# Two images in the tail of a convolution and attention kernel: side by side, or image 0 ahead

## The diff under test

The loops over both images become functions of one image, and each engine calls them in a new order. TensorE now finishes image 0's convolution before it starts image 1's own taps, and does image 0's queries, keys, values and scores between these taps; image 0's transposes, sums and result then stand between image 1's steps. ScalarE and VectorE follow the same order. The joined taps of an image wait for that image's three copies of py2 alone. The six products of zeros between the scores and the transposes are left out.

```diff
--- before.py
+++ after.py
@@ -605,24 +605,37 @@
             for b in range(B):
                 act.wait_ge(low_dve, b + 1)
                 act.activation(attn[:, b], fine(b), ACT.Exp, bias=low[:, b:b + 1], scale=-1.0, accum_out=esum[:, b:b + 1]).then_inc(exp2_act, 1)
-            for b in range(B):
+            def joined_weights(b):
                 act.wait_ge(gw_pe, b + 1)
                 act.copy(gw[:, b], PB[0:KX * C4, 4 * b + 1, 0:KX * C]).then_inc(gw_act, 1)
-            for b in range(B):
+
+            def last_relu(b):
                 act.wait_ge(fus_pe, b + 1)
                 act.activation(x5[:, b], PB[:, 4 * b + 2, 0:PX], ACT.Relu, bias=bn(bn_bias, 5), scale=bn(bn_scale, 5)).then_inc(x5_act, 1)
 
-
-            for b in range(B):
+            def last_queries(b):
                 act.wait_ge(qk3_pe, b + 1)
                 act.activation(q_s[:, b], PB[:, 4 * b, 0:PX], ACT.Identity, bias=q_bias, scale=float(C) ** -0.5).then_inc(q3_act, 1)
-            for b in range(B):
+
+            def last_exps(b):
                 act.wait_ge(low3_dve, b + 1)
                 for h in range(2):
                     act.activation(pix[:, b, h], PB[:, 4 * b + 1, PX * h:PX * h + PX], ACT.Exp, bias=low3[:, b, h:h + 1], accum_out=sum4[:, b, h:h + 1]).then_inc(exp3_act, 1)
-            for b in range(B):
+
+            def last_turn(b):
                 act.wait_ge(turn3_pe, b + 1)
                 act.copy(pix_t[:, b, 0], PB[:, 4 * b + 3, 0:PX]).then_inc(pt_act, 1)
+
+            joined_weights(0)
+            last_relu(0)
+            joined_weights(1)
+            last_queries(0)
+            last_exps(0)
+            last_relu(1)
+            last_turn(0)
+            last_queries(1)
+            last_exps(1)
+            last_turn(1)
 
 
         @block.vector
@@ -900,26 +913,41 @@
                 dve.tensor_scalar(attn[:, b], attn[:, b], erec[:, b:b + 1], col("gamma"), ALU.mult, ALU.mult).then_inc(attn_dve, 1)
 
 
-            for b in range(B):
+            def last_keys(b):
                 dve.wait_ge(qk3_pe, b + 1)
                 dve.tensor_scalar(k_s[:, b], PB[:, 4 * b + 2, 0:PX], col("bk"), None, ALU.add).then_inc(k3_dve, 1)
                 dve.wait_ge(vw_pe, b + 1)
                 dve.tensor_copy(vw[:, b].rearrange("p h c -> p (h c)"), PB[:, 4 * b + 3, 0:2 * C]).then_inc(vw_dve, 1)
-            for b in range(B):
+
+            def last_maximum(b):
                 dve.wait_ge(score3_pe, b + 1)
                 dve.tensor_reduce(low3[:, b], PB[:, 4 * b + 1].rearrange("p (h n) -> p h n", h=2), AX.X, ALU.max, negate=True).then_inc(low3_dve, 1)
-            for b in range(B):
+
+            def last_probabilities(b):
                 dve.wait_ge(exp3_act, 2 * b + 2)
                 own.link(dve.reciprocal(rec4[:, b], sum4[:, b]))
                 for h in range(2):
                     dve.tensor_scalar(pix[:, b, h], pix[:, b, h], rec4[:, b, h:h + 1], None, ALU.mult).then_inc(pix_dve, 1)
-            for b in range(B):
+
+            def last_turn(b):
                 dve.wait_ge(turn3_pe, b + 1)
                 dve.tensor_copy(pix_t[:, b, 1], PB[:, 4 * b, 0:PX]).then_inc(pt_dve, 1)
-            dve.wait_ge(wvo_act, 2)
-            for b in range(B):
+
+            def last_sum(b):
+                dve.wait_ge(wvo_act, 2)
                 dve.wait_ge(out3_pe, b + 1)
                 dve.scalar_tensor_tensor(result[:, b], PB[:, 4 * b + 2, 0:PX], o_bias, x5[:, b], ALU.add, ALU.add).then_inc(res_dve, 1)
+
+            last_keys(0)
+            last_maximum(0)
+            last_probabilities(0)
+            last_turn(0)
+            last_keys(1)
+            last_maximum(1)
+            last_sum(0)
+            last_probabilities(1)
+            last_turn(1)
+            last_sum(1)
 
 
         @block.tensor
@@ -1260,31 +1288,25 @@
                 for h in range(2):
                     ins = mm(energy(b), tx[:, b, h, 0:C2], tx[:, b, h, C2:TXW], start=h == 0, stop=h == 1)
                 ins.then_inc(energy_pe, 1)
-            pe.wait_ge(x4p_pool, 1)
-            own_taps(0, range(0, 2))
-            for b in range(B):
+            def fine_energy(b):
                 pe.wait_ge(eout_dve if b == 0 else eout_act, 1)
                 mm(fine(b), e_out[:, b, 0:C], e_out[:, b, C:EW], start=True, stop=True).then_inc(fine_pe, 1)
-            own_taps(0, range(2, 6))
-            for b in range(B):
+
+            def joined_weights(b):
                 pe.wait_ge(attn_dve, b + 1)
                 for s in range(KX):
                     ins = mm(PB[C4 * s:C4 * s + C4, 4 * b + 1, 0:KX * C], attn[:, b], fus[:, s::KX], start=True, stop=True, tile_position=(0, C4 * s), skip_group_check=True)
                 ins.then_inc(gw_pe, 1)
-            own_taps(0, range(6, 9))
-            pe.wait_ge(x4p_pool, B)
-            own_taps(1, range(0, 9))
-            pe.wait_ge(py2_pool, KX * B)
-            for b in range(B):
+
+            def joined_taps(b):
+                pe.wait_ge(py2_pool, KX * b + KX)
                 pe.wait_ge(gw_act, b + 1)
                 for dy in range(KX):
                     src = py2[:, b, 2 + PW * dy:2 + PW * dy + H * PW].rearrange("p (y x) -> p y x", x=PW)[:, :, 0:W]
                     ins = mm(PB[:, 4 * b + 2, 0:PX], gw[:, b, C * dy:C * dy + C], src, start=False, stop=dy == KX - 1, skip_group_check=True)
                 ins.then_inc(fus_pe, 1)
 
-
-            pe.wait_ge(wvo_act, 2)
-            for b in range(B):
+            def last_products(b):
                 pe.wait_ge(x5_act, b + 1)
                 for k in range(2):
                     ins = mm(PB[:, 4 * b + 2 * k, 0:PX], l3[:, C * k:C * k + C], x5[:, b], start=True, stop=True)
@@ -1292,26 +1314,52 @@
                 for h in range(2):
                     ins = mm(PB[:, 4 * b + 3, C * h:C * h + C], x5[:, b, C * h:C * h + C], wvo[:, :], start=True, stop=True)
                 ins.then_inc(vw_pe, 1)
-            for b in range(B):
+
+            def last_scores(b):
                 pe.wait_ge(q3_act, b + 1)
                 pe.wait_ge(k3_dve, b + 1)
                 for h in range(2):
                     ins = mm(PB[:, 4 * b + 1, PX * h:PX * h + PX], q_s[:, b, C * h:C * h + C], k_s[:, b], start=True, stop=True)
                 ins.then_inc(score3_pe, 1)
-            keep_warm(2, 6)
-            for b in range(B):
+
+            def last_turns(b):
                 pe.wait_ge(vw_dve, b + 1)
                 for h in range(2):
                     pe.wait_ge(pix_dve, 2 * b + h + 1)
                     for k in range(2):
                         ins = pe.transpose(PB[:, 4 * b + 3 * (1 - k), C * h:C * h + C], pix[:, b, h, C * k:C * k + C], ident)
                 ins.then_inc(turn3_pe, 1)
-            for b in range(B):
+
+            def last_sums(b):
                 pe.wait_ge(pt_act, b + 1)
                 pe.wait_ge(pt_dve, b + 1)
                 for h in range(2):
                     ins = mm(PB[:, 4 * b + 2, 0:PX], vw[:, b, h], pix_t[:, b, h], start=h == 0, stop=h == 1)
                 ins.then_inc(out3_pe, 1)
+
+            pe.wait_ge(x4p_pool, 1)
+            own_taps(0, range(0, 2))
+            fine_energy(0)
+            fine_energy(1)
+            own_taps(0, range(2, 6))
+            joined_weights(0)
+            own_taps(0, range(6, 9))
+            joined_taps(0)
+            joined_weights(1)
+            pe.wait_ge(x4p_pool, B)
+            own_taps(1, range(0, 2))
+            pe.wait_ge(wvo_act, 2)
+            last_products(0)
+            own_taps(1, range(2, 5))
+            last_scores(0)
+            own_taps(1, range(5, 9))
+            joined_taps(1)
+            last_turns(0)
+            last_products(1)
+            last_scores(1)
+            last_sums(0)
+            last_turns(1)
+            last_sums(1)
 
 
 # ---- launch: eight cores, two images each; the host lays the inputs out ----
```

## The computation

```python
    def _L2_conv_ref(...):
        ...
        attention = jax.nn.softmax(energy_new, axis=-1)
        out = jnp.einsum('bcd,bdn->bcn', attention, pq2)
        out = out.reshape(B, C, H, W)
        out = gamma[0] * out + x
        out = jax.lax.conv_general_dilated(out, fus_w, window_strides=(1, 1), padding=((1, 1), (1, 1)), dimension_numbers=('NCHW', 'OIHW', 'NCHW'))
        out = out + fus_b[None, :, None, None]
        out = jax.nn.relu(_bn(out, bn3_g, bn3_b, bn3_m, bn3_v))
        return out

    def _L3_conv_ref(x, Wq, bq, Wk, bk, Wv, bv, Wo, bo):
        ...
        scores = jnp.einsum('bci,bcj->bij', qf, kf) * C ** (-0.5)
        attn = jax.nn.softmax(scores, axis=2)
        out = jnp.einsum('bcj,bij->bci', vf, attn).reshape(B, C, H, W)
        out = _conv1x1(out, Wo, bo)
        return x + out
    ...
    x = _L2_conv_ref(x, ...)
    x = _L3_conv_ref(x, ...)
    return x
```

## Where the time went without the edit

| | before |
|---|---|
| median of 3 runs | 175.95 us (175.01 to 176.41) |
| the profiled execution | 175.32 us |
| its span on the slowest core (core 7) | 173.3 us |
| spans of the 8 cores | 170.1 to 173.3 us |
| TensorE busy | 157.9 us (91%) |
| VectorE busy | 122.3 us (71%) |
| ScalarE busy | 99.3 us (57%) |

### Profiler output for the unedited kernel

One profiled execution on the slowest core, in us unless ns is written; L12 is line 12 of the kernel. 1 busy time (PEld: TensorE's weight loads), 2 busy tenths in 40 slices (PEclk: granted clock), 3 DMA queues, 4 the chain that ended last, 5 costly groups with the idle time before them and its releaser, 6 DMA issues.

```text
span 173.3 us, 3294 instructions; the slowest of 8 cores (170.1 to 173.3 us)
## 1 busy us (share of the span) xinstructions
PE 157.9 (91%) x1306; PEld 101.9 (59%) x1306; DVE 122.3 (71%) x306; ACT 99.3 (57%) x210; POOL 19.5 (11%) x41
## 2 busy tenths in 40 slices
PE   6796989899489999999999998899999988999983
PEld 2474757455469788865555543355554536768942
DVE  0974359998959997965279996599999972300482
ACT  2854357946013324344269995799999956320350
POOL 3639000320500020000000000000000001500000
PEclk9999699999969999999999999999999999999999
DMA  5514388400000000000000000000000000000001
GB/s 142 110 18 57 100 215 247 171 0 6 4 0 0 0 0 0 4 0 0 4 2 0 0 4 0 0 0 4 2 0 4 0 0 2 0 4 0 0 0 61
DMA packets 2851, 5.01 MB, mean 29 GB/s; under 512 B 1426, under 2 KB 2132, under 8 KB 2708
## 3 DMA queue, kind: packets, MB, share of 16 engines
q1 hardware_dynamic: 2064, 4.24, 8.7%
q10 hardware_dynamic: 772, 0.56, 1.5%
HBM read 4.48 MB, written 0.32 MB: 28 GB/s over the span
## 4 chain that ended last, share of the span: by engine, by line
PE 70%; DVE 15%; ACT 5%; DMA 4%; issue 3%; ACTq 1%; DVEq 0%
PE PB L1131 18%; PE PB L1122 14%; PE PB L1098 7%; PE PB L1240 5%; PE PB L994 4%; DVE conv L773 3%; PE PB L943 3%; DMA bias_rows<-postab 2%; DMA early_pack<-in_early 2%; PE PB L1110 2%; DVE prob L743 2%; DVE x2p L763 2%; PE PB L1092 2%; PE PB L1163 2%; PE PB L1282 1%
## 5 line engine op out<-in xcount | busy, mean ns | idle before, releaser
L836 DVE TENSOR_SCALAR prob<-t,adder_pack 128x512 f32<-128x512 f32 (+1 forms) x86 | 33.0, 470 | 0.1
L1131 PE MATMUL PB<-products,adder_pack 128*32 128x512 f32 x104 | 30.6, 604 | 0.4 <-ACT products L551 0.4
L1131 PE MATMUL PB<-prob,adder_pack 128*32 128x512 f32 x152 | 30.6, 597 | 0.0
L551 ACT ACTIVATE products<-PB,n3a 128x512 f32<-128x512 f32 x52 | 30.2, 896 | 0.5 <-DVE t L876 0.5
L1122 PE MATMUL PB<-prob,adder_pack 128*32 128x512 f32 (+1 forms) x110 | 20.7, 561 | 0.0
L1122 PE MATMUL PB<-products,adder_pack 128*32 128x512 f32 (+1 forms) x66 | 19.2, 554 | 0.0
L551 ACT ACTIVATE products<-t2p,n2a 128x512 f32<-128x512 f32 x27 | 16.8, 714 | 2.7 <-DVE t2p L867 2.7
L836 DVE TENSOR_SCALAR prob<-t2p,adder_pack 128x512 f32<-128x512 f32 x45 | 17.9, 490 | 0.1
L1098 PE MATMUL PB<-x2p,ffw 128*128 128x256 f32 x72 | 17.1, 382 | 0.0
L1131 PEld LDWEIGHTS PB<-prob,adder_pack 128*32 128x32 f32 x152 | 13.1, 108 | 5.7 <-DVE prob L836 1.4
L932 PE MATMUL PB<-zeros 128*128 128x512 bf16 x47 | 13.6, 421 | 1.3 <-POOL zeros L357 1.3
(11 more groups left out here) (262 smaller groups left out, 262.9 us busy)
## 6 DMA issues: line engine op xcount, KB each, us to landing
ffw<-in_dw SPq DMA_DIRECT2D x1, 1152.0 KB, 11.8
late_pack<-in_late SPq DMA_DIRECT2D x1, 864.0 KB, 14.4
ffn_pack<-in_ffn SPq DMA_DIRECT2D x1, 594.0 KB, 5.4
adder_pack<-in_adder SPq DMA_DIRECT2D x1, 407.5 KB, 12.6
attn_pack<-in_attn SPq DMA_DIRECT2D x1, 386.0 KB, 7.1
bias_rows<-in_mask ACTq DMA_DIRECT2D x1, 320.0 KB, 6.5
x_raw<-in_x SPq DMA_DIRECT2D x2, 128.0 KB, 3.5
out<-result SPq DMA_DIRECT2D x2, 128.0 KB, 1.7
```

The lines of the kernel that those rows point to most:

```text
L551: act.activation(slot[:, 0:PX] if len(src.shape) == 2 else slot, src, ACT.Abs, bias=bias, scale=0.5).then_inc(unit_act, 1)
L836: dve.tensor_scalar(slot[:, 0:PX] if len(src.shape) == 2 and src.shape[-1] == PX else slot, src, w, None, ALU.max).then_inc(unit_dve, 1)
L1131: ins = mm(PB[P1 * j:P1 * j + P1, 3], sel32[:, P1 - 1 - u % P1:2 * P1 - 1 - u % P1], slot, start=False, stop=False, tile_position=(0, P1 * ...
```

## Expected

TensorE was taken to bound up to image 1's scores, then a chain across engines. Image 0's work ahead, 2.20 us, less 1.0 us back gives +1.2 us (177.2); 0.6 us of clock makes +1.8: 177.8 us, range 176.4 to 179.2.

## Timing with the edit

The edit cost 0.93% of the run time.

The changed kernel takes 177.09 us (median of 12 runs), the kernel before 175.38 us in the same comparison. The ratio is 1.0093, with a 95% interval of 1.0053 to 1.0132: slower by 0.9%, or 1.63 us. Runs in which the chip was disturbed (one of 195.82 us among these) are left out of the ratio.

The account below looks back on a forecast made before the run.

Parts of the forecast that it names:

- the two likeliest cases: Whole kernel's time: within 1% of the kernel before, chance 0.42, or slower by over 1%, chance 0.52.
- the one that was given 0.42: Whole kernel's time: within 1% of the kernel before, chance 0.42.
- the one given 0.52: Whole kernel's time: slower than the kernel before by over 1%, chance 0.52.
- What bounds the change: From 149.8 us to image 1's score products TensorE alone, without a gap; then VectorE, ScalarE and TensorE alternate.
- The delay: Image 0's products and scores, 2.20 us, go ahead of image 1's joined taps; its last Relu starts that much later.
- What comes back: After its last Relu, image 1 goes through the attention alone and queues less: 1.0 us back.
- The zeros: Without them TensorE idles about 1.8 us ahead of image 1's transposes; a lower clock then costs 0.6 us.
- The last 1.6 us of products: Products at the kernel's end, part of which would run slower after the idle time; 0.6 us counted.
- The absolute time: Whole changed kernel: 177.8 us, range 176.4 to 179.2 us.
- The strongest way to end not slower: Image 1's lone chain sheds over 2 us of queueing and the clock holds, for about 175.7 us.

## Review

### Why the prediction was right

The time fell within the range. It rose by 0.93%, just short of the 1% at which the two likeliest cases were parted, so the case that came is the one that was given 0.42, not the one given 0.52; the interval reaches over both. The cause is the one that was named: **image 0's products and scores were put in front of image 1's joined taps, on a TensorE that had no idle time there.** They take 2.16 us on the chain that ends last. On cores where the clock held, the tail (from the own taps that follow the fine energy products to the end of image 1's result) grew from 21.39 to 22.89 us, by 1.50 us; the measured time grew by 1.63 us. With image 0's attention moved back behind those taps and the convolution's new order kept, the tail was 21.78 us; with the zeros put back and everything else changed, it stayed at 22.89 us.

- *What bounds the change.* Said: TensorE without a gap up to image 1's scores, then a chain across engines. It held. What is put on TensorE ahead of image 1's joined taps arrives in full as a delay of image 1's Relu.
- *The delay, forecast 2.20 us from image 0's products and scores.* The term was the right one, and its price was right (2.16 us on the chain; 2.18 us between the kernel with them moved back and the changed one). What was left out is 0.32 us for the convolution's own new order: in the chains of waits the joined weights take 0.78 us twice instead of 1.42 us once, and the own taps 7.50 us instead of 7.31 us, whether image 0's products and scores stand between them or not. So the delay was 2.50 us.
- *What comes back, forecast 1.0 us.* Measured 1.00 us: image 1's chain from its Relu to its result took 8.96 us instead of 9.96 us. 0.39 us had been its products' wait behind image 0's, 0.40 us its scores', 0.21 us a wait in the exponentials and the sums.
- *The zeros, forecast 1.8 us of idle time and 0.6 us through the clock.* The mechanism was right; the size was too large, and the working of neither number was shown. The idle time was 1.65 us. The transposes behind it took 0.63 us on every core, as before; the clock fell later, within the last sums, on six of eight cores, and cost 0 to 0.73 us a core, 0.26 us on average. The last 1.6 us of products had been counted as exposed; only part of the last 1.10 us was. The two errors, 0.3 us too little on the order and 0.3 us too much on the clock, nearly cancel, and that is luck: 1.50 + 0.26 is 1.76 us by the traces, and 1.63 us (0.93 to 2.32) by the times of the runs.
- *The absolute time.* 177.8 us was said and 177.09 us measured. 0.57 us of this is that the kernel before took 175.38 us in the comparison of 12 runs rather than 175.95 us in the 3 runs of before.
- *The strongest way to end not slower, that image 1's chain sheds over 2 us.* It did not: image 1's own steps, each waiting for the one before on another engine, fill 8.96 us with no work of image 0 in the way, and only 1.00 us had been queueing.

The Trainium skill, "Perfetto Trace Analysis", section "Optimization Strategy", says that a kernel with several regimes may gain from interleaving them. No run here shows a gain: in this tail the interleaving put 2.16 us of image 0's work ahead of image 1's Relu, where TensorE had no idle time, and cost 1.5 us.

### What to carry to other kernels

Running one image ahead should be judged by whether its work falls into idle time of the engine that sets the pace. Here that engine had none: the work put ahead of the last image's Relu was paid in full, and only the queueing among the images behind that point came back, 2.50 us against 1.00 us. Placed behind the last image's taps, image 0's products had run from 161.14 to 162.45 us, in part beside image 1's Relu on ScalarE (161.18 to 161.75 us), and had held up image 1's queries by 0.39 us.
The Trainium skill, "TensorE: Matmul & The Clock Gate", section "What's actually happening", says that the gate's window runs freely and does not start with the kernel, and that the clock has two levels. The trace agrees with the two levels as far as it goes: stretches wholly on one side show 0.50 or 1.00, and 0.58 belongs to a stretch that holds the change. No run here shows the window itself; that cores with the same gap fell at different points or not at all would fit one that runs freely.

The order of the same matmuls had a small price too: with the order of the convolution's matmuls changed and nothing else put ahead of image 1's Relu, that Relu came 0.32 us later. It is not the number of pieces: 18 matmuls of own taps took 4.08 us in one run and 4.09 us in three with image 0's products and scores between them. But six of them right behind joined weights took 1.49 us, against 1.30 us behind image 0's products. Why is not shown.
